# Perceiver block: the loop over two pairs written out on every engine

**Trace summary.** One profiled execution on the slowest core, in us unless ns is written; L12 is line 12 of the kernel. 1 busy time (PEld: TensorE's weight loads), 2 busy tenths in 40 slices (PEclk: granted clock), 3 DMA queues, 4 the chain that ended last, 5 costly groups with the idle time before them and its releaser, 6 DMA issues.

```text
span 1668.0 us, 25432 instructions
## 1 busy us (share of the span) xinstructions
PE 1570.4 (94%) x7924; PEld 1280.5 (77%) x7924; DVE 1358.4 (81%) x2525; ACT 1148.5 (69%) x1476; POOL 762.3 (46%) x731
## 2 busy tenths in 40 slices
PE   7899999999999999999999999999999899999974
PEld 6677777787887778787787877777788777887853
DVE  5788988978889778988879897897888779897742
ACT  3676777776777766777677777767677677677632
POOL 4444543555444454643455453355543445462221
PEclk9999999999999999999999999999999999999985
DMA  4011110011110011111001111001101001100000
GB/s 156 21 36 34 36 34 18 22 35 39 34 38 34 3 38 35 37 34 38 14 23 37 35 37 35 18 21 35 39 34 38 26 10 37 34 15 14 17 15 2
DMA packets 21428, 52.30 MB, mean 31 GB/s; under 512 B 4329, under 2 KB 12690, under 8 KB 20882
## 3 DMA queue, kind: packets, MB, share of 16 engines
q1 hardware_dynamic: 21266, 50.32, 9.1%
HBM read 49.00 MB, written 1.18 MB: 30 GB/s over the span
## 4 chain that ended last, share of the span: by engine, by line
PE 54%; POOL 14%; issue 12%; DVE 10%; ACT 6%; DMA 1%; ACTq 0%; DVEq 0%; POOLq 0%; SPq 0%
PE score_ps L1030 20%; PE out_ps L1030 19%; POOL ctx L273 8%; DVE p_lo L841 4%; PE bank_a L1125 4%; ACT p_hi L731 2%; PE bank_a L1194 2%; POOL o_t L659 2%; PE bank_b L1081 2%; POOL rstd L267 2%; ACT L764 1%; PE bank_b L1114 1%; PE bank_a L1186 1%; PE bank_b L1186 1%; PE bank_a L1133 1%
## 5 line engine op out<-in xcount | busy, mean ns | idle before, releaser
L824 ACT ACTIVATE expo<-score_ps 128x1024 f32<-128x1024 f32 (+1 forms) x416 | 427.8, 1028 | 307.2 <-PE score_ps L1030 307.0
L841 DVE TENSOR_TENSOR p_lo<-expo,p_hi 128x1024 fp32r<-128x1024 f32 (+1 forms) x416 | 548.9, 1319 | 38.5 <-ACT p_hi L731 24.5
L731 ACT CAST p_hi<-expo 128x1024 fp32r<-128x1024 f32 (+1 forms) x416 | 433.8, 1043 | 36.7 <-DVE expo L1015 27.5
L1015 DVE TENSOR_SCALAR expo<-expo 128x1024 f32<-128x1024 f32 (+1 forms) x416 | 343.0, 825 | 110.9 <-ACT expo L824 109.9
L273 POOL TENSOR_SCALAR ctx<-ctx,neg_mean,rstd 128x127 f32<-128x127 f32 (+1 forms) x416 | 358.3, 874 | 3.2
L1030 PE MATMUL score_ps<-q_hi,xt_hi 128*128 128x512 f32 (+1 forms) x832 | 297.4, 439 | 11.0 <-issue 9.6
L1030 PE MATMUL out_ps<-p_hi,xh_hi 128*128 128x512 f32 (+1 forms) x832 | 263.1, 397 | 14.5 <-issue 7.2
L1030 PE MATMUL score_ps<-q_lo,xt_hi 128*128 128x512 f32 (+1 forms) x832 | 261.3, 396 | 0.0
L1030 PE MATMUL score_ps<-q_hi,xt_lo 128*128 128x512 f32 (+1 forms) x832 | 259.4, 393 | 0.0
L1030 PE MATMUL out_ps<-p_lo,xh_hi 128*128 128x512 f32 (+1 forms) x832 | 259.0, 393 | 0.0
L1030 PE MATMUL out_ps<-p_hi,xh_lo 128*128 128x512 f32 (+1 forms) x832 | 258.4, 392 | 0.0
(11 more groups left out here) (181 smaller groups left out, 1890.5 us busy)
## 6 DMA issues: line engine op xcount, KB each, us to landing
ctx<-in_ctx SPq DMA_DIRECT2D x32, 768.0 KB
shared<-recip_row SPq DMA_DIRECT2D x32, 512.0 KB, 3.7
kept_sb<-in_kept SPq DMA_DIRECT2D x1, 1412.0 KB
once_sb<-in_once SPq DMA_DIRECT2D x1, 1161.0 KB, 8.4
project_sb<-in_project SPq DMA_DIRECT2D x1, 1090.0 KB, 5.1
ctx<-in_ctx SPq DMA_DIRECT2D x32, 32.5 KB
xq<-in_x SPq DMA_DIRECT2D x16, 64.0 KB, 4.3
res<-in_x SPq DMA_DIRECT2D x16, 64.0 KB, 3.9
```

The lines of the kernel that those rows point to most:

```text
L731: nc.scalar.copy(p_hi[i % P_BUFFERS][0:m, :], e_buffer(parity, i)[0:m, :]).then_inc(p_hi_ready, 1)
L824: nc.scalar.activation(e_buffer(it.parity, i)[0:m, :], score_ps[i % 2][0:m, :], ACT.Exp).then_inc(exp_ready, 1)
L841: nc.vector.tensor_tensor(p_lo[k][0:m, :], e_buffer(parity, i)[0:m, :], p_hi[k][0:m, :].bitcast(f32), ALU.subtract).then_inc(p_lo_ready, 1)
L1015: nc.vector.tensor_scalar(e, e, float(np.exp(-CLIP)), float(np.exp(CLIP)), ALU.max, ALU.min).then_inc(clipped, 1)
```

**Timings so far.**

- time, median of 3 runs: 1663.26 us (1661.26 to 1665.21)
- the profiled execution's own time, its span: 1669.84 us, 1668.0 us
- busy: PE, PEld, DVE, ACT, POOL: 94%, 77%, 81%, 69%, 46%
- instructions: 25432
- instruction queues (q8, q14): 80 packets, 1.31 MB, and 82 packets, 0.67 MB
- mean granted clock of PE: 0.978
- from one write of y_out to the next, in an order that starts at 263.5 us: 97.7, 99.5, 97.8, 101.8, 97.8, 99.9, 97.8, 99.7, 97.8, 99.9, 102.6, 97.6, 97.5 us
- granted clock of these stretches: 0.97 in the fourth, 0.98 in the eleventh and in the last, else 1.00

**Reference program.**

```python
def xattn(latents, context):                # 16 heads of 64
    q = heads(layernorm(latents) @ Wq)
    k, v = split(layernorm(context) @ Wkv)  # 1601 rows
    attn = softmax(clip(q @ k.T * 64 ** -0.5, -11, 11))
    return merge(attn @ v) @ Wo + bo

def attn(h):                                # 16 query heads, 4 kv heads, rope, causal
    q, k, v = rope(h @ Wq), rope(h @ Wk), h @ Wv
    return merge(softmax(mask(q @ k.T * 64 ** -0.5)) @ v) @ Wo

def ffn(x):                                 # 8 experts of 32, the one with the largest logit
    y = sum((argmax(x @ Wg.T) == e) * (gelu((xhat * s[e] + b[e]) @ W1[e] + b1[e]) @ W2[e] + b2[e])
            for e in range(8))
    return y

x = x + xattn(layernorm(x), ctx)
x = x + attn(layernorm(x))
x = x + ffn(layernorm(x))
```

**Change tried.** The loop over laps of two iterations, with the iteration behind it, becomes a loop of Python that writes iterations 2 to 14 out one after the other. The work, its order on each engine and all waits between engines stay; the jumps go, and each semaphore count, buffer address and row of a transfer that was computed from the loop's register becomes a constant.

```diff
             iteration(Iteration(-1, 1, prep=True))
             iteration(Iteration(0, 0, tiles=True, prep=True))
             iteration(Iteration(1, 1, tiles=True, front=True, prep=True))
-            with engine.Fori(0, (PAIRS - 4) // 2) as two:
-                iteration(Iteration(2 * two + 2, 0, tiles=True, front=True, back=True, prep=True))
-                iteration(Iteration(2 * two + 3, 1, tiles=True, front=True, back=True, prep=True))
-            iteration(Iteration(PAIRS - 2, 0, tiles=True, front=True, back=True, prep=True))
+            for p in range(2, PAIRS - 1):
+                iteration(Iteration(p, p % 2, tiles=True, front=True, back=True, prep=True))
             iteration(Iteration(PAIRS - 1, 1, tiles=True, front=True, back=True))
             iteration(Iteration(PAIRS, 0, front=True, back=True))
             iteration(Iteration(PAIRS + 1, 1, back=True))
```

**Estimate beforehand.** PE was taken to set the pace. Jumps (9.8 us) plus the loop's exit (3.6 us) gave 13.4 us off 1663.3 us, 1649.9 us, put at 1651 us for possible waits for DVE; range 1646 to 1658 us.

**Effect.** The kernel now needs 0.7% less time.

The written-out kernel takes 1652.6 us (median of 4 runs, 1648.4 to 1656.1) against 1662.4 us for the kernel before. The ratio of the runs is 0.993, with a 95% interval from 0.9909 to 0.995: 0.7% faster, in the forecast range of 1646 to 1658 us. The profiled execution took 1656.07 us, its span is 1653.7 us, 14.3 us less than before.

A forecast was written before the change was run, and what follows sets the result against it.

The forecast's parts named there:

- PE sets the pace, so only what stops PE counts: Steady pairs: PE is busy 95.5 to 96 of 97.7 to 99.9 us; only stops of PE or engines it awaits count.
- 1.95 us for each of five jumps, 9.8 us: Stretches between y_out writes at clock 1.00: 99.75 us with a jump, 97.8 without; removing five jumps saves 9.8 us.
- The way out of the loop costs more, 3.6 of its 5.0 us should go: Stretch taken for the loop's exit: 102.6 against 97.6 us; 3.6 us of PE's wait for POOL's att should go.
- Constants bring nearly nothing: Constants instead of register values: 97.6 us against 97.8 us for a looped stretch without a jump; gain counted as zero.
- Nor should more instructions be fetched: Instruction queues: 1.98 MB for 25,432 executed instructions means laps are already fetched anew, so straight code should not fetch more.
- Some jump time may turn into waits for DVE: At the removed jumps, DVE uses the time to catch up; the forecast was therefore put at 1651 instead of 1649.9 us.
- A stop like that of the jump at each boundary in straight code, 1679 us: Counter-case: instruction supply stops PE 2.8 us at each of 13 boundaries, 8 x 1.95 us more; any slowdown had chance 0.03.

The follow-up runs named there:

- the kernel with 70 empty instructions: The written-out kernel with 70 empty instructions added at the start of PE's stream: 1656.3 us, ratio 0.9952 to the kernel before.

**Why the prediction was right, and where one of its steps was not.**

The main cause of the 0.7% is shown: PE's five jumps back over two iterations. The trace before records the branch of each with 3.4 to 3.6 us, and each stopped PE for 2.3 to 3.2 us (14.4 us in all), while PE's queue fetched two blocks of 16 KB. With only PE's stream written out the kernel took 1647.8 us (ratio 0.992), with all streams but PE's written out 1663.5 us (1.001). Two laps of six iterations, with all counts from registers and one jump left, took 1653.2 us (0.994). With everything written out and five loops of two laps over one empty instruction put where the jumps had been, the time stayed at 1652.0 us (0.9935).

The Trainium skill says the same in "Runtime: NRT & Kernel Launch", section "Instruction fetch mechanics": fetching runs ahead in sequence, and a taken branch to a target that is not held forces a fetch before execution can go on. The traces agree: a branch of 3.45 us, with 1.8 and 0.9 us of standing still behind it, and with packets of 16 KB at 405.6 and 408.8 us. The Trainium skill also puts a compare-and-branch at about 108 ns, in "Advanced Engine Details and Errata", section "Control Flow Timing". The traces here differ, and their figures count: on PE about 0.08 us where it is not taken, 0.21 to 0.23 us where it jumps back over a few instructions, and 3.3 to 3.9 us for the long jumps.

Point by point:

- "PE sets the pace, so only what stops PE counts": right. ACT, DVE, POOL and the issuing queue gave nothing by losing their jumps.
- "1.95 us for each of five jumps, 9.8 us": the mechanism was right, the term too small. The five stretches took 500.8 us before and would take 488.4 us at the 97.7 us that four of them take now (97.68 on the mean), 12.4 us less. The prediction took the four whose clock stayed at 1.00 and left the fifth out, which took 101.8 us. There the clock fell behind the stop (from 606.3 to 613 us the granted clock was 0.52, nearly all at the 1.2 GHz level), and that is part of the jump's price: with one jump left it happened again (102.6 us), with PE alone looped in two stretches of five (100.4 and 100.3 us).
- "The way out of the loop costs more, 3.6 of its 5.0 us should go": this is the step that failed. The prediction took the slow stretch of 1253.2 to 1355.8 us for the one in which the loop is left. PE's last branch, the one not taken, starts at 1399.3 us, so the exit lies in the next stretch. The branch took 0.08 us there, and the stretch 97.6 us: leaving the loop cost nothing, and neither did it with two laps (97.7 us) or with PE alone looped (97.6 us). The 5.3 us wait for POOL in the slow stretch goes back to a small write of 1276.0 us that landed after 2.8 us in place of 1.3 us, because two of its 32 packets started only when a fetch of PE's instructions had ended. POOL's att began 29.3 us behind that write's issue, 25.7 us one pair later; of these 3.6 us the write is 1.5, the broadcast behind it 0.6, and POOL's own work, which ran longer, the rest. Its stretch fell by 4.9 us in the kernel after, but a stretch of 103.0 us with the same wait (5.4 us) and the same late write (3.1 us) came up at 360 us, so the two cancel.
- The rows that spoke against it were at hand: the branch record at 1399.3 us, and POOL, which PE waited for, standing idle for the broadcast. At 1283.3 us and one pair later:

```profile
1283.33 3.90 POOL L659 TENSOR_TENSOR o_t<-o_t,shared 128x512 f32<-128x512 f32 x2 [12.59 <-DMA shared<-recip_row]
...
1383.92 3.10 POOL L659 TENSOR_TENSOR o_t<-o_t,shared 128x512 f32<-128x512 f32 x2 [10.56 <-DMA shared<-recip_row]
```

- "Constants bring nearly nothing": right, though the stretch that it was read from (97.6 us) is the one with the loop's exit and still half from registers. The looped stretches without a jump went from 97.8 to 97.6 us, 0.8 us in all.
- "Nor should more instructions be fetched": right, 1.46 MB in place of 1.98 MB.
- "Some jump time may turn into waits for DVE": no. The waits for DVE's p_lo stayed (6.4 and 6.5 us). It turned into waits for POOL's att, 7.5 us more, and most of that was in the sum already, as this used the lengths of stretches and not the idle time.
- "A stop like that of the jump at each boundary in straight code, 1679 us": did not happen; issue time in the whole span is 2.4 us, at most 0.2 us at a time. The written-out pair that was cited against it was looped in its first half.

The sum of the profiled executions closes: 12.4 us (jumps) + 4.9 (the slow stretch before) - 5.3 (the new slow stretch) + 0.8 (looped pairs without a jump) + 1.7 (the last stretch, 97.5 to 95.8 us, its clock back at 1.00) - 0.1 = 14.4 us, and 14.3 us between the spans. The forecast of 13.4 us was near this as a total by luck, because two errors met: the jump term was 2.6 us too small, and the exit term of 3.6 us should have been about -0.4 us (4.9 - 5.3), and nothing at all for the exit itself. The last stretch was not in the sum. The medians are 9.8 us apart, less than the forecast, for the profiled execution before, from which its terms were read, was one of the slower ones (1669.84 us).

Open: whether it is better to leave the other engines looped. With PE alone written out the median is 4.8 us lower than with all five. In the profiled executions 5.6 us of the difference are the slow stretch (97.4 against 103.0 us) and 2.7 us the four other stretches in which only the other engines jump (96.9 to 97.2 against 97.6 to 97.7 us). But the intervals of the two ratios (0.9892 to 0.9944, 0.9909 to 0.995) overlap.

**What to carry to other kernels.**

On the engine that sets the pace a jump back over a long loop body was lost time here: compare the stretches with and without the jump, take the average over all of them, slow ones included, and write out that engine's stream, or make the laps longer. The other engines stayed looped at no cost, and counts from registers cost nothing that shows. Before a slow stretch is put down to a change of the program's form, look up at which time the branch was executed. Then follow the wait back to what its releaser waited for.

**What the runs showed of the hardware.**

- A jump over two iterations of PE's stream (2129 recorded instructions) takes 3.3 to 3.9 us and in the kernel before cost 2.3 to 3.2 us of standing still, 2.1 us net (99.75 against 97.68 us), and 4.1 us there and 4.9 us with two laps where the clock fell behind it. One over a few instructions takes 0.21 to 0.23 us and costs nothing that shows in the stretches. From the branch to the next lap SyncE and POOL needed 0.3 us over laps of 97 and 120 recorded instructions, and 4.2 and 2.5 us over laps of 277 and 348.
- A stop of 1.8 us and a second of 0.5 us were followed by a stretch at half clock in the kernel before (0.52 from 606.3 to 613 us); the stops at the other four jumps were not. In the kernel after, where PE waited 5.4 us, up to 413 us, the granted clock was 0.50 from 413 to 417 us and 1.00 from 418 us on.
- A 4 KB write took 1.3 to 2.0 us 236 times, and 2.5 to 3.1 us all 20 times that a 16 KB fetch of PE's instructions started 0.3 to 1.1 us behind its issue; two of its 32 packets then started as the fetch's packet ended. In the full stretches between writes of y_out this was seen seven times in six traces, and six of these stretches took 102.6 to 103.9 us in place of 97.7 us, through a dependent broadcast, POOL and PE. No kernel moved the fetch on purpose.
- Executions of one kernel differ: the kernel with 70 empty instructions ran between 1652.2 and 1663.3 us. The slowest of them is the profiled one, with two such stretches; whether the others had fewer was not traced.
